# Routing a second expert layer during attention, with scatters to one region per expert

## The chip, the cores and the metric

The kernel runs on one core of a Trainium2 chip. The metric is device time of one execution in microseconds (us); lower is better. The engines of the core are TensorE (PE in the rows), VectorE (DVE), ScalarE (ACT), GpSimd (POOL) and SyncE (SP, which here only issues DMAs). Each works through its own queue in order and waits on semaphores.

## The reference

A block in three parts on 16 sequences of 256 tokens of 128 numbers (4096 tokens): half a mixture-of-experts step, causal attention with 16 heads of 8 and RoPE, and the same mixture-of-experts step with the same weights again. Each part works on normalised rows and adds to `x`:

```
x = x + 0.5 * moe(layernorm(x))
x = x + attention(layernorm(x))
x = x + 0.5 * moe(layernorm(x))

def moe(xt):                       # 4096 x 128, 8 experts, width 512
    G, I = top_k(sigmoid(xt @ Wg), 2)
    y_e  = gelu(xt @ W1[e] + b1[e]) @ W2[e] + b2[e]
    return sum over the two chosen e of G * y_e
```

## The kernel before, in words

Numbers that must keep float32 precision are split into a high and a low float16 half (`xn_hl`, `w1_hl`, `hid_hl`), and a product takes three matrix products.

**An expert layer** (`ffn(k)`, k = 0 and 1) first routes all 4096 tokens: TensorE transposes the normalised rows, makes logits, VectorE finds the two best experts of each token, and a prefix count over all tokens gives each of the 8192 (token, expert) pairs a slot in a list sorted by expert, each expert's part filled up to tiles of 256 slots. The inverse list, from slot to token, comes from 64 one-hot matrix products (`oh_lo`, `oh_hi`). Then a loop runs over 39 tiles (`NJ`) of 256 slots in three rotating buffers. Per tile GpSimd issues two indirect DMAs that gather the rows from `xn_table` in HBM into `xs` (L464); TensorE transposes them (L713) and makes the first products (12 of 256 columns, L724 to L726), ScalarE applies the GELU (L872), VectorE splits the result in halves (L1207, L1209), TensorE makes the second products (24, L738 to L740), VectorE adds the bias into `ys` (L1216). In the first layer SP writes each `ys` to `y_table` in slot order, and attention gathers from there. In the second layer GpSimd scatters `ys` to the tokens' places in `y_table` with two more indirect DMAs per tile (L470), and at the end SP loads `y_table` in token order, VectorE, ScalarE and GpSimd form the weighted sums, and SP stores `x`.

**Attention** is a pipeline of turns (`sequences`, `turn`), one per sequence b, each of 12 steps n. A turn makes the scores of sequence b, the row maxima of b + 1 (VectorE, L949), projections, RoPE and transposes of b + 2, the combination of the first layer's outputs of b + 3 (`combine`) and their gathers for b + 4, and the division, output projection and addition to `x` of b - 1. The code of each engine writes this order out by hand. `statistics` (step 3) takes the statistics of the rows of b + 3 and of the finished rows of b - 2, `deviation_pow` makes mean and deviation of them on GpSimd, and `after` (start of a turn on VectorE) writes the finished rows of b - 3 as halves to `xn_hl` for the second layer. Three further turns after the last sequence only drain this. When all turns are over, the second layer's routing starts.

## Time and profile before

| | us |
|---|---|
| median of 3 runs (lowest, highest) | 864.58 (858.1, 866.16) |
| the profiled execution | 864.32 |
| its span, first to last instruction | 862.5 |
| TensorE, VectorE, GpSimd, ScalarE busy | 626.8, 616.8, 447.8, 364.0 |

Span and busy times come from one profiled execution; its own time lies 1.8 us above its span. A share over the whole span says little here, since the stages have different limits: preparation and first routing to about 95 us, first expert loop to 236, attention to 570, second routing to 627, second expert loop to 832, last sums to the end.

### The profile page before, as it was taken

The numbers are of one execution on the slowest core, as the hardware profiler recorded it, in microseconds if no ns is written. First come the engines' busy times: TensorE is split into PE (matmuls) and PEld (weight loads), VectorE is DVE, ScalarE is ACT, GpSimd is POOL, SyncE is SP. The second block draws the span as 40 slices with busy tenths as digits, with TensorE's granted clock in tenths as the row PEclk, the third lists the DMA queues.
The fourth block names the chain that finished last, engine by engine and source line by source line (L and its number), as shares of the span: only waits on it lengthen the run. The fifth ranks groups of instructions, "written<-read, shape, count | busy, mean of one in ns | idle before, by whom it ended". The sixth has DMA issues, their size and how long they took to land.

```text
span 862.5 us, 19616 instructions
## 1 busy us (share of the span) xinstructions
PE 626.8 (73%) x6653; PEld 425.7 (49%) x6653; DVE 616.8 (72%) x1426; ACT 364.0 (42%) x767; POOL 447.8 (52%) x562
## 2 busy tenths in 40 slices
PE   0401499999717999999999999971187766768830
PEld 0301388888603455554555545450166655656630
DVE  7999378887557588999989998558745544545436
ACT  1630144544302466666766666651033322232214
POOL 5455677777064134343344411211577777777754
PEclk9999999999855699999999999975569999898765
DMA  8060133334210000001001000000011111111229
GB/s 233 1 195 0 35 77 80 87 83 78 46 40 25 2 14 21 20 14 38 14 21 44 14 1 3 25 25 1 6 44 47 53 51 47 53 51 51 53 81 245
DMA packets 48958, 43.52 MB, mean 50 GB/s; under 512 B 6816, under 2 KB 41920, under 8 KB 48864
## 3 DMA queue, kind: packets, MB, share of 16 engines
q0 software_dynamic: 9536, 19.55, 9.6%
q1 hardware_dynamic: 39328, 22.72, 9.3%
q8 instruction: 59, 0.97, 0.5%
q14 instruction: 35, 0.29, 0.1%
HBM read 25.73 MB, written 16.52 MB: 49 GB/s over the span
## 4 chain that ended last, share of the span: by engine, by line
PE 43%; DVE 27%; POOL 14%; issue 8%; DMA 5%; SPq 1%; ACT 1%; DVEq 0%; POOLq 0%; ACTq 0%
POOL y_table L470 7%; POOL xs L464 7%; DVE q_s L949 5%; DVE oh_lo L1163 4%; PE bank L739 4%; PE bank L738 3%; PE bank L543 3%; PE bank L617 3%; PE bank L740 3%; PE bank L724 3%; DMA xs<-xn_table,idx 2%; PE bank L725 2%; PE bank L726 2%; PE bank L567 2%; DVE ln_w L257 2%
## 5 line engine op out<-in xcount | busy, mean ns | idle before, releaser
L872 ACT ACTIVATE hid<-bank,b_c 128x256 f32<-128x256 f32 x312 | 122.5, 475 | 279.6 <-PE bank L726 279.6
L464 POOL DMA_INDIRECT xs<-xn_table,idx x156 | 178.7, 1146 | 57.7 <-issue 38.4
L949 DVE TENSOR_REDUCE q_s<-bank 128x2 f16<-128x512 f32 (+1 forms) x192 | 128.7, 692 | 26.0 <-PE bank L552 16.4
L738 PE MATMUL bank<-w_hl,hid_hl 128*128 x624 | 133.8, 235 | 8.5 <-DVE ys L1216 7.5
L789 ACT ACTIVATE hid<-bank 128x512 f32<-128x512 f32 x192 | 113.1, 595 | 56.1 <-PE bank L540 30.3
L739 PE MATMUL bank<-w_hl,hid_hl 128*128 x624 | 132.2, 235 | 0.1
L740 PE MATMUL bank<-w_hl,hid_hl 128*128 x624 | 131.6, 234 | 0.0
L1200 DVE COPY xT<-bank 128x512 f16<-128x512 f16 x78 | 33.1, 425 | 125.9 <-PE bank L713 125.9
L1209 DVE TENSOR_TENSOR hid_hl<-hid,hid_hl 128x1024 f16<-128x1024 f32 x78 | 95.5, 1225 | 2.7
L724 PE MATMUL bank<-xT,w_hl 128*128 128x256 f16 x312 | 93.5, 300 | 5.2 <-DVE xT L1200 5.1
L725 PE MATMUL bank<-xT,w_hl 128*128 128x256 f16 x312 | 93.0, 298 | 0.0
L470 POOL DMA_INDIRECT y_table<-ys,idx x78 | 80.0, 1025 | 24.9 <-issue 21.3
L726 PE MATMUL bank<-xT,w_hl 128*128 128x256 f16 x312 | 92.3, 296 | 0.0
L426 POOL DMA_INDIRECT yg<-y_table,pos_u x64 | 62.8, 981 | 40.8 <-DMA y_table<-ys 23.3
L738 PEld LDWEIGHTS bank<-w_hl,hid_hl 128*128 128x128 f16 x624 | 64.9, 104 | 17.3 <-issue 13.3
L713 PE MATMUL bank<-ident_h,xs 128*128 128x128 f16 x312 | 32.8, 232 | 52.8 <-DMA xs<-xn_table,idx 52.7
L445 POOL COPY v_ext<-v_tmp 128x128 f32<-128x128 f32 x32 | 9.4, 319 | 113.3 <-PE bank L571 110.4
L739 PEld LDWEIGHTS bank<-w_hl,hid_hl 128*128 128x128 f16 x624 | 64.8, 104 | 7.0 <-issue 0.4
L740 PEld LDWEIGHTS bank<-w_hl,hid_hl 128*128 128x128 f16 x624 | 65.8, 105 | 0.0
L1207 DVE CAST hid_hl<-hid 128x1024 f16<-128x1024 f32 x78 | 54.8, 703 | 0.7 <-ACT hid L872 0.5
L713 PEld LDWEIGHTS bank<-ident_h,xs 128*128 128x128 f16 x312 | 23.1, 103 | 63.1 <-DMA xs<-xn_table,idx 49.8
L457 POOL TENSOR_TENSOR oh_hi<-oh_hi,pow_c 128x624 bf16<-128x624 bf16 x16 | 27.0, 1686 | 50.6 <-DVE oh_lo L1163 50.6
(208 smaller groups left out, 1409.5 us busy)
## 6 DMA issues: line engine op xcount, KB each, us to landing
y_table<-ys SPq DMA_DIRECT2D x39, 128.0 KB, 1.8
xn_table<-xn_hl SPq DMA_DIRECT2D x8, 512.0 KB, 5.0
w_hl<-y_table SPq DMA_DIRECT2D x16, 256.0 KB, 5.0
xs<-xn_table,idx POOLq DMA_INDIRECT x156, 2.7
x<-in_L_attn_x SPq DMA_DIRECT2D x4, 512.0 KB, 6.5
stage<-in_L_ffn_W SPq DMA_DIRECT2D x2, 1024.0 KB, 6.9
out<-x SPq DMA_DIRECT2D x8, 256.0 KB, 4.0
y_table<-ys,idx POOLq DMA_INDIRECT x78
```

Of the source, the lines that this page charges most:

```text
L464: pool.indirect_dma_start(out=xs[:, u, h, :], out_offset=None, in_=xn_table, in_offset=Offset(ap=idx[:, j, 0, h:h + 1], axis=0)).then_inc( ...
L470: pool.indirect_dma_start(out=y_table, out_offset=Offset(ap=idx[:, j, 1, h:h + 1], axis=0), in_=ys[:, u, h, :], in_offset=None).then_inc(f ...
L724: pe.matmul(dst, w[0], xT[:, u, 0, :], start=True, stop=False)
L725: pe.matmul(dst, w[0], xT[:, u, 1, :], start=False, stop=False)
L726: ins = pe.matmul(dst, w[1], xT[:, u, 0, :], start=False, stop=True)
L738: pe.matmul(dst, hh[0], w[0], start=(ft == 0), stop=False)
L739: pe.matmul(dst, hh[0], w[1], start=False, stop=False)
L740: ins = pe.matmul(dst, hh[1], w[0], start=False, stop=(ft == FT - 1))
L789: act.activation(pr[:, j % 2, part, :], bank[2 + n % 2][:, :], ACT.Exp, scale=SC).then_inc(at["exp"], 1)
L872: ins = act.activation(hid[:, u, ft, :], bank[2 * u + ft // 2][:, (ft % 2) * TILE:(ft % 2 + 1) * TILE], ACT.Gelu_apprx_tanh, bias=b1_c[:, ...
L949: dve.tensor_reduce(dst, bank[n % 2][:, :].rearrange("p (g k) -> p g k", g=ng), AX.X, ALU.max, negate=True).then_inc(at["max"], 1)
L1209: dve.tensor_tensor(hid_hl[:, u, 1, :, :], hid[:, u, :, :], hid_hl[:, u, 0, :, :], ALU.subtract).then_inc(f["hs"], 1)
```

## The change

**Routing while attention runs.** The second layer's routing is cut into chunks (two sequences each, the last four one each) and written into the turns. The turn of sequence b handles the finished rows of b - 2: ScalarE writes the normalised rows (`rows_out`, step 0) and their high half (step 2), GpSimd the low half (`low_rows`), TensorE transposes them (step 7), ScalarE copies the transposes back (step 9), TensorE makes the logits (step 10), VectorE takes them out of PSUM (`evacuate`, step 11). `after` is gone; `statistics` moves from step 3 to step 6. `route` is a chunk's choice of experts and its places in five stages: an even turn has stages 0 and 1 (steps 2 and 4), the next odd turn stages 2, 3 and 4 (steps 0, 2 and 11); the last two turns have all five. The running counts per expert come from the chunk before, so a place in the expert's own region is known at once.

**One region per expert.** `region` in HBM has 4352 rows for each expert; a row holds the two halves and one word, the place of its output in `y_table`. GpSimd scatters the rows of a sequence with four indirect DMAs (`send`), SP having copied them in SBUF for the second expert. After the last turn come the rest of the routing, the tile tables (`tables`), and blank rows behind each expert's last row (SP). The inverse list and its one-hot products are gone from the second layer.

**The second expert loop.** SP loads each tile with one plain DMA from a row number in a register; GpSimd only scatters `ys`; VectorE makes the scatter's places from the word in each row (`index`, two operations per tile). The last loads of `y_table` read 2 KB per partition in one piece instead of four of 512 B. In the queues:

VectorE, end of an odd turn of attention, before (`q_s<-bank` is a maximum, `hid_hl<-bank` the copy of transposed queries and keys):

```order
L1032 TENSOR_TENSOR q_s<-rot,q_s 128x16x8 [waits at_hi]
L1033 TENSOR_TENSOR k_s<-rot,k_s 128x16x8
L949 TENSOR_REDUCE q_s<-bank 128x4 [waits at_S]
L1032 TENSOR_TENSOR q_s<-rot,q_s 128x16x8 [waits at_hi]
L1033 TENSOR_TENSOR k_s<-rot,k_s 128x16x8
L949 TENSOR_REDUCE q_s<-bank 128x2 [waits at_S] x2
L1071 COPY hid_hl<-bank 128x4x128 [waits at_S,at_ST,at_qkT]
L1071 COPY hid_hl<-bank 128x4x128
```

and in the changed kernel:

```order
L1187 TENSOR_REDUCE q_s<-bank 128x4 [waits at_S]
L1384 TENSOR_TENSOR q_s<-rot,q_s 128x16x8 [waits at_hi]
L1385 TENSOR_TENSOR k_s<-rot,k_s 128x16x8
L1187 TENSOR_REDUCE q_s<-bank 128x2 [waits at_S] x2
L1216 TENSOR_SCALAR lg<-bank 128x16 [waits rt_lgt]
L1273 TENSOR_TENSOR cum<-bank,base_c 128x8x4 [waits rt_posm]
L1276 TENSOR_TENSOR tot<-oh,cum 128x64 [waits s_dve]
L1279 TENSOR_REDUCE pos<-tot 128x2x4 [waits s_dve]
L1281 CAST slab<-pos 128x2x4 [waits s_dve]
L1422 COPY hid_hl<-bank 128x4x128 [waits at_S,at_ST,at_qkT]
L1422 COPY hid_hl<-bank 128x4x128
```

The evacuation of the logits and the four operations of stage 4 stand between the last maximum and the copies.

TensorE, steps 10 and 11 of the same turn, before (`hid_hl` are queries and keys; the last row begins the transposes of the next queries and keys):

```order
L543 MATMUL bank<-hid_hl 128x256
L552 MATMUL bank<-hid_hl 128x256
L526 MATMUL bank<-mask_kq,ident_b 128x2x128 [waits at_exp]
L533 MATMUL bank<-mask_qk,ident_b 128x2x128 [waits at_max]
L543 MATMUL bank<-hid_hl 128x256
L552 MATMUL bank<-hid_hl 128x256
L543 MATMUL bank<-hid_hl 128x256
L552 MATMUL bank<-hid_hl 128x256
L630 MATMUL bank<-ident_h,q_s 128x128 [waits at_lo]
```

and in the changed kernel (`md`, `sc` are a chunk's choices and running counts, `wg_hl` the router's weights, `xnT` the transposed rows):

```order
L672 MATMUL bank<-hid_hl 128x256
L681 MATMUL bank<-hid_hl 128x256
L760 MATMUL bank<-md,below 128x32 [waits rt_posc,rt_memb,rt_Tc]
L761 MATMUL bank<-sc,ones_h 128x32
L747 MATMUL bank<-wg_hl,xnT 128x8 [waits rt_Tc]
L748 MATMUL bank<-wg_hl,xnT 128x8
L749 MATMUL bank<-wg_hl,xnT 128x8
L747 MATMUL bank<-wg_hl,xnT 128x8
L748 MATMUL bank<-wg_hl,xnT 128x8
L749 MATMUL bank<-wg_hl,xnT 128x8
L655 MATMUL bank<-mask_kq,ident_b 128x2x128 [waits at_exp]
L662 MATMUL bank<-mask_qk,ident_b 128x2x128 [waits at_max]
```

The places of the chunk and the logits come between the two steps, behind a wait for ScalarE's copy of the transposed rows (`rt_Tc`).

GpSimd in a turn of attention that has both, before (`v_ext` are the values of a coming sequence, `yg` the gathers, `ln_s` the first operation of `deviation_pow`):

```order
L445 COPY v_ext<-v_tmp 128x16x8 [waits at_vtmp,at_PV]
L445 COPY v_ext<-v_tmp 128x16x8
L426 DMA yg<-y_table,pos_u 128x128 [waits at_stats]
L426 DMA yg<-y_table,pos_u 128x128 x3
L291 TENSOR_TENSOR ln_s<-stats 128x4 [waits at_dev,at_stats]
```

and in the changed kernel:

```order
L569 COPY v_ext<-v_tmp 128x16x8 [waits at_vtmp,at_PV]
L569 COPY v_ext<-v_tmp 128x16x8
L547 DMA yg<-y_table,pos_u 128x128 [waits at_stats]
L547 DMA yg<-y_table,pos_u 128x128 x3
L530 TENSOR_TENSOR slab<-xo,slab 128x2x128 [waits rt_high]
L538 DMA region<-slab 34816x258 [waits rt_copy,rt_posc]
L538 DMA region<-slab 34816x258 x3
L366 TENSOR_TENSOR ln_s<-stats 128x4 [waits at_dev,at_stats]
L367 TENSOR_TENSOR ln_s<-stats 128x4
```

The low half (from `xo`) and the four scatters into `region` stand between the gathers and the deviation.

The diff, cut to its core:

```diff
+        CHUNKS = [(i, 2) for i in range(0, B - 4, 2)] + [(i, 1) for i in range(B - 4, B)]
+        LAST = len(CHUNKS) - 1
+        assert CH // 2 == 4
+
+        region = nc.dram_tensor("region", [NROW, RW], F16, kind="Internal").ap()
...
+        def steps_of(b):
+
+
+            table = {}
+            if 4 <= b < B - 2 and b % 2 == 0:
+                table = {2: ((b - 4) // 2, 0), 4: ((b - 4) // 2, 1)}
+            elif 4 <= b < B - 2:
+                table = {0: ((b - 5) // 2, 2), 2: ((b - 5) // 2, 3), 11: ((b - 5) // 2, 4)}
+            elif b in (B - 2, B - 1):
+                c = B // 2 - 3 + b - (B - 2)
+                table = {0: (c, 0), 2: (c, 1), 4: (c, 2), 6: (c, 3), 11: (c, 4)}
+            return table
+
+        def sent_in(b):
+
+            if b < B - 2:
+                return [b - 6] if b >= 6 else []
+            return [2 * b - (B + 4), 2 * b - (B + 3)]
...
+            for i in range(B):
+                sp.wait_ge(rt["split"], i + 1)
+                if i > 0:
+                    sp.wait_ge(rt["copy"], 16 * i)
+                sp.dma_start(xr[:, 1, 2 * i:2 * i + 2, 0:2 * D], xr[:, 0, 2 * i:2 * i + 2, 0:2 * D]).then_inc(rt["copy"], 16)
...
+            sp.wait_ge(rt["blank"], 1)
+            for e in range(E):
+                r = sp.value_load(blank_row[0:1, e:e + 1], min_val=0, max_val=NROW - TILE)
+                sp.dma_start(region[bass.ds(r, TILE), :].rearrange("(p s) w -> p (s w)", p=P), blank).then_inc(rt["blanked"], 16)
+            sp.wait_ge(rt["blanked"], 16 * E)
+            sp.wait_ge(rt["sent0"], 16 * NT)
+            sp.wait_ge(rt["sent1"], 16 * NT)
+            sp.wait_ge(rt["row0"], 1)
+            for j in range(NJ):
+                u = j % 3
+                r = sp.value_load(row0[0:1, j:j + 1], min_val=0, max_val=NROW - TILE)
+                if j >= 3:
+                    sp.wait_ge(f["rows_in"], j - 2)
+                    sp.wait_ge(f["yi"], j - 2)
+                sp.dma_start(xs[:, u, :, :], region[bass.ds(r, TILE), :].rearrange("(s p) w -> p s w", p=P)).then_inc(f["got"][u], 16)
...
+                def low_rows(i):
+                    ts = slice(2 * i, 2 * i + 2)
+                    pool.wait_ge(rt["high"], i + 1)
+                    pool.tensor_tensor(xr[:, 0, ts, D:2 * D], xo[:, :, :], xr[:, 0, ts, 0:D], ALU.subtract).then_inc(rt["split"], 1)
+
+                def send(i):
+                    c = i // 2 if i < B - 4 else i - (B // 2 - 2)
+                    pool.wait_ge(rt["posc"], c + 1)
+                    pool.wait_ge(rt["copy"], 16 * (i + 1))
+                    for t in (2 * i, 2 * i + 1):
+                        for kk in range(TOPK):
+                            pool.indirect_dma_start(out=region, out_offset=Offset(ap=pos2_u[:, kk, t:t + 1], axis=0),
+                                                    in_=xr[:, kk, t, :], in_offset=None).then_inc(rt[f"sent{kk}"], 16)
 
...
                     rows()
-                    if not idle(b):
+                    if has(-2):
+                        low_rows(b - 2)
+                    for m, i in enumerate(sent_in(b)):
+                        if m == 1:
+                            deviations()
+                        send(i)
+                    if len(sent_in(b)) < 2:
                         deviations()
                     if has(2):
                         wait(pool, "PV", 4 * (b + 1))
@@ -447,38 +571,43 @@
                 for u in range(3):
...
+                send(B - 4)
+                deviate(B, B % 2)
+                for i in range(B - 3, B):
+                    send(i)
...
                 def scatter(j, u):
+                    pool.wait_ge(f["yi"], j + 1)
                     pool.wait_ge(f["y"], j + 1)
                     for h in range(SUB):
-                        pool.indirect_dma_start(out=y_table, out_offset=Offset(ap=idx[:, j, 1, h:h + 1], axis=0),
+                        pool.indirect_dma_start(out=y_table, out_offset=Offset(ap=yi[:, j, h:h + 1], axis=0),
                                                 in_=ys[:, u, h, :], in_offset=None).then_inc(f["put"][u], 16)
 
                 for j in range(NJ):
                     i, u = divmod(j, 3)
+                    if k > 0:
+                        scatter(j, u)
+                        continue
...
+                def rows_turned(i):
+
+
...
+                    for t in range(2):
+                        for h in range(2):
+                            ins = pe.transpose(row_bank(i)[:, :].bitcast(F16)[:, (2 * t + h) * P:(2 * t + h + 1) * P],
+                                               xr[:, 0, 2 * i + t, h * D:(h + 1) * D], ident_h[:, :])
+                    ins.then_inc(rt["T"], 1)
+
+                def logits_of(i):
+                    pe.wait_ge(rt["Tc"], i + 1)
+                    for t in range(2):
+                        dst = row_bank(i)[:, 2 * P + t * E:2 * P + (t + 1) * E]
+                        pe.matmul(dst, xnT[:, 0, t, 0, :], wg_hl[:, 0, :], start=True, stop=False)
+                        pe.matmul(dst, xnT[:, 0, t, 1, :], wg_hl[:, 0, :], start=False, stop=False)
+                        ins = pe.matmul(dst, xnT[:, 0, t, 0, :], wg_hl[:, 1, :], start=False, stop=True)
+                    ins.then_inc(rt["lgt"], 1)
+
+                def positions(c):
+
+
+                    t = chunk(c)[1]
+                    dst = place_bank(c)[:, 320:320 + E * t]
+                    pe.wait_ge(rt["memb"], c + 1)
+                    if c > 0:
+                        pe.wait_ge(rt["posc"], c)
+                    pe.matmul(dst, below[:, :], counts(md, c)[:, :, 1:t + 1], start=True, stop=False)
+                    pe.matmul(dst, ones_h[:, :], counts(sc, c)[:, :, 0:t], start=False, stop=True).then_inc(rt["posm"], 1)
+
...
+                            rows_turned(b - 2)
+                        if has(-2) and n == 10:
+                            pe.wait_ge(rt["Tc"], b - 1)
+                            if 11 in todo:
+                                positions(todo[11][0])
...
+                        if b >= 2:
+                            pe.wait_ge(rt["lgc"], b - 1)
+                        if 11 in todo:
+                            pe.wait_ge(rt["posc"], todo[11][0] + 1)
...
+                def rows_out(i):
+                    act.wait_ge(at["dev"], i + 5)
+                    if i > 0:
+                        act.wait_ge(rt["split"], i)
+                    for t in range(2):
+                        ins = act.activation(xo[:, t, :], x[:, 2 * i + t, :], ACT.Identity, bias=shift_s[:, i % 2, 2 + t:3 + t],
+                                             scale=rstd_s[:, i % 2, 2 + t:3 + t])
+                    ins.then_inc(rt["xo"], 1)
+
+                def high_rows(i):
+                    act.wait_ge(rt["xo"], i + 1)
+                    act.activation(xr[:, 0, 2 * i:2 * i + 2, 0:D], xo[:, :, :], ACT.Copy).then_inc(rt["high"], 1)
...
+                def rows_back(i):
+                    act.wait_ge(rt["T"], i + 1)
+                    if i > 0:
+                        act.wait_ge(rt["lgt"], i)
+                    act.activation(xnT[:, 0, 0:2, :, :].rearrange("p a b c -> p (a b c)"), row_bank(i)[:, :].bitcast(F16)[:, 0:4 * P],
...
+                        if has(-2) and n == 0:
+                            rows_out(b - 2)
+                        if has(-2) and n == 2:
+                            high_rows(b - 2)
+                        if has(-2) and n == 9:
+                            rows_back(b - 2)
...
-                    if has(-2):
-                        dve.wait_ge(at["xadd"], b - 1)
-                    for n, k in ((0, 3), (2, -2)):
+                    if has(-1):
+                        dve.wait_ge(at["xadd"], b)
+                    for n, k in ((0, 3), (2, -1)):
                         for t in range(2):
...
+                def evacuate(i):
+                    dve.wait_ge(rt["lgt"], i + 1)
+                    dve.tensor_scalar(lg[:, 2 * i:2 * i + 2, :].rearrange("p t e -> p (t e)"), row_bank(i)[:, 2 * P:2 * P + 2 * E], SAT, None,
+                                      ALU.min).then_inc(rt["lgc"], 1)
...
+                def route(c, stage):
+                    ts, tn = chunk(c)
+                    m, run = counts(md, c), counts(sc, c)
+                    if stage == 0:
+                        dve.wait_ge(rt["lgc"], sum(CHUNKS[c]))
+                        best(lg, 0, ts, tn)
+                    elif stage == 1:
...
+                            dve.wait_ge(rt["const"], 1)
+                        first_of(1, ts, tn)
+                        st.did(dve.tensor_tensor(m[:, :, 1:tn + 1].rearrange("p e t -> p t e"), oh[:, 0, ts, :], oh[:, 1, ts, :], ALU.add))
+                        st.wait()
+                        st.did(dve.tensor_tensor_scan(run.rearrange("p e t -> p (e t)"), (keep5 if tn == 4 else keep3)[:, :, :]
...
+                        st.wait()
+                        dve.nop().then_inc(rt["memb"], 1)
+                    else:
...
+                        dve.wait_ge(rt["posm"], c + 1)
+                        st.did(dve.tensor_tensor(q, place_bank(c)[:, 320:320 + E * tn].rearrange("p (e t) -> p e t", e=E),
+                                                 base_c[:, :].unsqueeze(2).broadcast_to([P, E, tn]), ALU.add))
+                        st.wait()
...
+                        st.did(dve.tensor_reduce(pos[:, :, ts], part, AX.X, ALU.add))
+                        st.wait()
+                        dve.tensor_copy(pos2_u[:, :, ts], pos[:, :, ts]).then_inc(rt["posc"], 1)
...
+                    todo = steps_of(b)
...
+                        if (has(3) or has(-1)) and n == 6:
+                            statistics(b, 1 - par, has)
...
+                        if has(-2) and n == 11:
+                            evacuate(b - 2)
+                        if n in todo:
+                            route(*todo[n])
...
+                low_rows(B - 2)
+                for stage in range(4):
+                    route(LAST - 2, stage)
+                divide(B)
+                route(LAST - 2, 4)
+                evacuate(B - 2)
+                route(LAST - 1, 0)
+                add_out(B)
+                statistics(B, 1 - B % 2, lambda k: k == -1)
+                for stage in range(1, 5):
+                    route(LAST - 1, stage)
+                low_rows(B - 1)
+                evacuate(B - 1)
+                for stage in range(5):
+                    route(LAST, stage)
+                tables()
...
+                def index(j, u):
+                    dve.wait_ge(f["got"][u], 16 * (j // 3 + 1))
+                    for h in range(SUB):
+                        ins = dve.tensor_scalar(yi[:, j, h:h + 1], xs[:, u, h, 2 * D:RW].bitcast(I32), valid[:, j, h:h + 1], pad[:, j, h:h + 1],
+                                                ALU.mult, ALU.add)
+                    ins.then_inc(f["yi"], 1)
```

## Rows read from the trace of the kernel before

**Rows 1.** Line 724 in the first, then the second expert loop: nanoseconds, first and last start.
```profile
L724 PE MATMUL bank<-xT,w_hl x156: 272/273/421, 97.6 to 224.2; 128*128 128x256 f16 x156
...
L724 PE MATMUL bank<-xT,w_hl x156: 272/273/421, 627.0 to 820.6; 128*128 128x256 f16 x156
```

**Rows 2.** Line 1216, the output tile, in the first, then the second loop.
```profile
L1216 DVE TENSOR_TENSOR ys<-bank,b_r x39: 415/417/425, 111.2 to 235.6; 128x256 f32<-128x256 f32 x39
...
L1216 DVE TENSOR_TENSOR ys<-bank,b_r x39: 416/423/425, 640.4 to 831.8; 128x256 f32<-128x256 f32 x39
```

**Rows 3.** Windows: us; busy PE, PEld, DVE, ACT, POOL (count); granted clock; DMA share, GB/s.
```profile
110.00:180.00 70.00, 69.58 (x871) 61.72 (x869) 56.21 (x87) 33.23 (x86) 54.20 (x43) 1.00 0.33 82
280.00:297.00 17.00, 16.68 (x116) 8.00 (x114) 8.39 (x20) 7.05 (x13) 2.50 (x9) 0.57 0.02 5
420.00:500.00 80.00, 78.78 (x868) 40.59 (x866) 73.52 (x205) 54.26 (x108) 30.31 (x68) 1.00 0.09 22
680.00:760.00 80.00, 56.51 (x592) 46.97 (x590) 39.07 (x61) 23.55 (x60) 61.73 (x61) 0.91 0.18 51
```

**Rows 4.** GpSimd in order of time, second loop: start, us, idle before.
```profile
631.59 0.94 POOL L464 DMA_INDIRECT xs<-xn_table,idx  x1 [0.30 <-issue]
...
635.73 1.62 POOL L464 DMA_INDIRECT xs<-xn_table,idx  x1 [0.30 <-issue]
```

**Rows 5.** VectorE in order of time, attention: three turn starts, then one turn.
```profile
281.60 0.59 DVE L1042 TENSOR_SCALAR xa<-x,mean_s,rstd_s 128x128 f32<-128x128 f32 x2
...
303.93 0.59 DVE L1042 TENSOR_SCALAR xa<-x,mean_s,rstd_s 128x128 f32<-128x128 f32 x2
...
321.83 0.59 DVE L1042 TENSOR_SCALAR xa<-x,mean_s,rstd_s 128x128 f32<-128x128 f32 x2
...
447.68 0.60 DVE L986 TENSOR_SCALAR xo<-x,mean_s,rstd_s 128x128 f32<-128x128 f32 x2
...
454.60 0.87 DVE L974 BATCH_NORM_STATS2 stats<-x 128x6 f32<-128x128 f32 x4
```

**Rows 6.** Chain of waits, the turn from 446.7: start, us, what.
```profile
446.66 0.61 PE bank L641 x8
...
456.43 0.65 DVE q_s L949
...
462.95 0.28 PE bank L533
```

**Rows 7.** TensorE in order of time, from attention's end to the second loop.
```profile
566.54 0.66 PE L596 MATMUL bank<-ident,o_sb 128*128 128x128 f32 x4 [0.72 <-ACT o_sb L828]
...
569.45 1.22 PE L622 MATMUL bank<-w_o,attT 128*128 128x128 f32 x4 [0.47 <-ACT attT L797]
...
626.98 0.39 PE L724 MATMUL bank<-xT,w_hl 128*128 128x256 f16 x1 [0.87 <-DVE xT L1200]
```

**Rows 8.** VectorE in order of time: dependent operations on few elements.
```profile
619.32 0.56 DVE L1177 SCALAR_TENSOR_TENSOR code_f<-code_f,exp_f 1x13 f32<-1x13 f32 x3
```

**Rows 9.** DMA issues: count, KB each, median us from issue to landing.
```profile
y_table<-ys SPq DMA_DIRECT2D x39, 128.0 KB, 1.8
...
xs<-xn_table,idx POOLq DMA_INDIRECT x156, 2.7
```

**Rows 10.** ScalarE in order of time, the same turn.
```profile
461.82 0.58 ACT L789 ACTIVATE hid<-bank 128x512 f32<-128x512 f32 x1
...
464.59 1.09 ACT L818 ACTIVATE hid_hl<-bank 128x512 f16<-128x512 f16 x2 [0.41 <-PE bank L632]
```

**Rows 11.** GpSimd in order of time, the same turn.
```profile
448.16 0.60 POOL L445 COPY v_ext<-v_tmp 128x128 f32<-128x128 f32 x2 [7.59 <-PE bank L571]
...
455.56 0.20 POOL L291 TENSOR_TENSOR ln_s<-stats 128x4 f32<-128x4 f32 x1 [1.79 <-DVE stats L974]
...
457.42 1.04 POOL L299 TENSOR_TENSOR rstd_s<-ln_s,small 128x4 f32<-128x4 f32 x1
```

**Rows 12.** VectorE in order of time, the last sums.
```profile
844.43 12.14 DVE L1248 SCALAR_TENSOR_TENSOR x<-w_hl,gate,x 128x128 f32<-128x128 f32 x24 [0.67 <-DMA w_hl<-y_table]
```

393 lines of the change are left out of this document (280 added, 113 removed).

## The prediction

> **What bounds the kernel now.** I read the table of windows first, then the two expert loops against each other, then the chain of waits inside one attention turn.
>
> The two expert loops run the same 39 tiles of the same matrix products, at different speeds. From its first product to its last `ys` the first takes 97.6 to 236.0 (235.6 + 0.42), 138.4 us; the second 627.0 to 832.2, 205.2 us [rows 1, 2]. In the first TensorE is busy 69.6 of 70 us, with GpSimd at 54.2; in the second TensorE has 56.5 of 80 and GpSimd 61.7 [rows 3]. The reason is GpSimd's queue: an indirect DMA holds it 0.94 us with 0.30 us of issue ahead of it, so the second loop's four per tile cost 5.0 us [rows 4]; its products, four of L724 per tile, advance (820.6 - 627.0) / 38.75 = 5.0 us per tile [rows 1]. That loop is bound by GpSimd, the first by TensorE.
>
> In attention a full turn lasts 17.9 us (303.93 to 321.83) [rows 5]. The chain of waits shows two halves: on TensorE without a hole from the transposes at 446.7 to 456.4, then on VectorE (maxima, RoPE) to 462.95, then TensorE again [rows 6]. Work added to VectorE is hidden in the first half and paid in the second.
>
> Between attention and the second loop nearly all is serial: the last output projection ends at 570.67, the first product of the loop starts at 626.98 [rows 7].
>
> **The second loop.** Gathers go, scatters stay: two indirect DMAs per tile in place of four. Alone, 2 x 1.24 = 2.5 us; at the mean of the first loop (54.2 us / 43 = 1.26, with 0.30 of issue) 2 x 1.56 = 3.1 us, just under the 3.2 us per tile that TensorE needs there (871 matmuls in 70 us, 40 per tile) [rows 3, 4]. So the loop becomes the first loop again. New on VectorE are two `index` operations per tile, about 0.2 us each by the small dependent ones [rows 8]: 56.2 us / 21.8 tiles = 2.6 becomes 3.0, still under 3.2. New on SP is the plain load, 128 KB in about 1.8 us by the nearest one, asked for three tiles (9 us) ahead [rows 9]. With three engines so near 3.2 I add 3 us for slips: 141.4, a gain of 63.8. Ends: 136 (its slow start shortened) and 160 (below).
>
> Here a rule of the Trainium skill speaks against the change. The trace has indirect DMAs of 1.62 us in place of 0.94, as at 635.73, where VectorE's two-input subtraction of the halves runs [rows 4]. The skill's page "GPSIMD Engine Reference" (section Specifications) says that GpSimd's SBUF interfaces are shared with VectorE and contend with instructions of two SBUF inputs. By that rule alone every scatter would cost 1.92 us with its issue and a tile 3.84; by the mean row of the first loop it costs 1.56. The first loop has the same subtraction and two indirect DMAs per tile too, so I take its mean.
>
> **The attention turns.** Removed from VectorE: `after`, 447.68 to about 449.0, 1.3 us [rows 5]. It lies in TensorE's half, so its end is worth nothing. Moved: the four statistics, 0.8 us to the next start [rows 5], go from step 3 (TensorE's half) behind step 6 (VectorE's half): +0.8 in every turn.
>
> Added in sequence order: ScalarE makes the normalised rows (steps 0, 2), GpSimd their low half, TensorE transposes them at step 7, ScalarE copies them back at step 9, TensorE waits for that copy and makes logits at step 10, VectorE evacuates at step 11 before the query transposes may start. ScalarE's exponential of step 9 starts at 461.82 [rows 10]; 0.8 + 0.1 later it ends at 463.3. The copy back (0.55, half of the 1.09 of the like pair) ends at 463.85, the logits near 464.2; TensorE's scores of step 11 then start, which were let go at 462.95 and with the statistics at 463.75 [rows 6, 10]: +0.45. The evacuation adds 0.2. ScalarE's steps 0 and 2 (two rows and a cast, together as many columns as that copy; 0.9 us with their fixed parts, an estimate) fall among exponentials that TensorE awaits two steps later: 0.2. An even turn: 0.8 + 0.45 + 0.2 + 0.2 = 1.65. An odd turn also runs stage 4 of the route (four dependent operations, 0.85) before the transposes: 2.5. The other 14 route operations lie in steps 0 to 4, covered by what `after` and the statistics left; without that cover they would cost 14 x 0.2 per two turns, 1.4 per turn.
>
> Sum: ten turns at a mean of 2.07 (20.7), two with rows but no route (3.3), the last two, without rotation or without maxima, 1.4 each (2.8), the first turns 2.2 (a deviation that moves from VectorE to GpSimd behind gathers; statistics): 29 us. Ends: 10 if only VectorE's net work counts (per two turns 18 route operations of 0.2 and two evacuations, less two times 1.3: 0.7 a turn), 69 if all of it is in sequence (0.8 + 1.5 ScalarE + 0.6 TensorE + 2.0 VectorE = 4.9 a turn). I take 29, as the chain row decides which half a piece falls into.
>
> GpSimd gets four scatters per turn. Its turn: `v_ext` 0.6, four gathers 5.0, low half about 0.6, four scatters 5.0, deviation 2.9 + 0.4 for two more operations [rows 4, 11]: 14.5 of 20. The deviation ends near 16.4 (statistics at 13.0) and is wanted at the next turn's start: 3.5 us spare, so no cost. The rule above would add 8 x 0.68 = 5.4 and fill the turn in the six turns that hold gathers and scatters.
>
> **Between attention and the loop.** Old clock of the trace, from the last copy of the attention sums, 566.5. VectorE now has 14 route operations of 0.2 before the division: +2.0. The projection ends at 573.0 instead of 570.7 (the logits lie between), addition and statistics 573.9, deviation on GpSimd 3.3: 577.2. Rows, transposes, logits and the route of the last sequence take about 7.7 (585), but GpSimd must send three sequences after the deviation: 12 x 1.25 = 15.0, to 592.2; the last one starts at 591.0 and lands 2.7 later, 593.7 [rows 9]. Eight blank blocks go out meanwhile on SP, from 585 on: 0 if hidden, 5.8 more if each waits for the other's 1.8 to land (599.5); I take 0. Tile load 0.4 + 1.9: 596; transposes 0.6, as the four at 566.54, and 0.87 of waiting for their copy, as ahead of 626.98 [rows 7]: 597.5, and with 1 us for handovers 598.5. Against 626.98: -28.5. Ends -33 and -20.
>
> **The end.** After the last `ys` everything stays but the layout of the y loads (2 KB per partition in one piece). VectorE's sums there take 0.5 us each, 24 in 12.14 [rows 12], so faster loads help the first two chunks only: -1, ends -3 and +2.
>
> **Sum.** The profiled execution took 864.3 us (span 862.5), the median of the runs is 864.6. 864.3 + 29 - 28.5 - 63.8 - 1 = 800.
>
> **Rivals.** (a) The turn pays its additions in sequence: 4.9 x 14 = 69 in place of 29, **840**. For it: TensorE waits in order, and a late copy on ScalarE holds all behind it. Against it: VectorE's and ScalarE's holes in rows 5, 6 and 10. (b) The scatters bound the second loop at 1.92 each: 39 x 3.84 + 10 to fill and drain = 160 in place of 141.4, **818**. (c) The loop doesn't run ahead: SP's loads arrive so late that a tile still takes 5.0 us; the loop gains nothing, **864**. It would need 15 us from wait to landing; the rows show 1.8 to 2.7. (d) Slower: TensorE's clock falls in attention, because it now waits in each turn. The turn from 281.60 took 22.3 us, with a mean granted clock of 0.57 (1.2 GHz for most of it) from 280 to 297 [rows 3, 5]. With 16 us of it at the low level and the rest at full, the low level stretches work 1.4 times, a turn to 24.7: + 6.8 x 14 = 95, **895**. It decides from about 10 of 14 turns at the low level (64 us). Against it: 78.8 us busy of 80 at 1.00 in the turns now; the added waits are some tenths of a microsecond.
>
> **How the numbers follow.** Forecast 0.66, (a) 0.15, (b) 0.11, (c) 0.02, (d) 0.03, others 0.03. Lowest: attention 10, loop 136, -33, -3: 864.3 + 10 - 33 - 69.2 - 3 = 769, all at once, so I end the range at 780; it goes up to (a), 840. One per cent, 8.6 us, is what this measurement tells from nothing; (d) and half of (c) lie above it: faster 0.95, same 0.02, slower 0.03.
>
> **What would show it.** Right: second loop 138 to 146 us with TensorE busy above 95%; turns of 19.3 to 20.6 us; first product 26 to 30 us sooner after the last attention copy; GpSimd back to back at the end of attention. Wrong: turns over 21 us (then see which semaphore TensorE waits for at step 10), scatters of 1.6 us and more all through the loop, blank blocks that land after the last scatter, or a granted clock of 0.5 inside attention.

## The result, and the profile after

The changed kernel takes 797.82 us in the median of four runs (796.46 to 801.62), the kernel before 863.46 (858.1 to 866.16); the ratio is 0.9254, with a 95% interval of 0.9197 to 0.9311. Forecast were 800, from 780 to 840. The profiled execution took 801.62, its span is 799.9. In four stages, forecast and measured against the span before (862.5):

| stage | forecast | measured |
|---|---|---|
| attention, to the last copy of its sums (566.49 before, 596.27 after) | +29 | +29.8 |
| from there to the loop's first product (60.5 before, 34.8 after) | -28.5 | -25.7 |
| second loop, first product to last `ys` (205.2 before, 137.1 after) | -63.8 | -68.2 |
| from there to the end (30.3 before, 31.8 after) | -1 | +1.5 |

The total is nearer than its parts, and inside attention the parts are further off still. In the series of six runs below, a run more than 1.5% above the fastest of its kernel counts as slow and is left out of the ratios, though not of the medians (two runs of the changed kernel, one of a later one).

**The second loop.** The first products of the loop in the changed kernel (nanoseconds, first and last start), which answer to [rows 1]:

```profile
L925 PE MATMUL bank<-xT,w_hl x156: 272/273/422, 631.0 to 757.0; 128*128 128x256 f16 x156
```

its output tiles, which answer to [rows 2]:

```profile
L1595 DVE TENSOR_TENSOR ys<-bank,b_r x39: 415/417/427, 644.4 to 767.7; 128x256 f32<-128x256 f32 x39
```

one stretch of it (us; busy PE, PEld, DVE, ACT, POOL; granted clock; DMA share, GB/s), which answers to the last row of [rows 3]:

```profile
680.00:740.00 60.00, 59.73 (x752) 53.20 (x750) 55.26 (x114) 29.77 (x76) 48.52 (x38) 1.00 0.30 84
```

and the group of its scatters (busy time, mean ns, idle time before them):

```profile
L600 POOL DMA_INDIRECT y_table<-ys,slab x78 | 100.4, 1287 | 48.6 <-DVE slab L1569 24.6 <-issue 22.6 <-DVE ys L1595 1.4
```

TensorE is busy 59.73 of 60 us, as in the first loop. GpSimd's queue is as full: 38 scatters hold it 48.52 us, and their issue, 38 x 0.30, makes it 59.9. Over the whole loop a scatter takes 1.287 us in the mean, so two of them with their issue are 3.2 us per tile, what TensorE needs at full clock; the 137.1 / 39 = 3.5 us of the whole loop hold its slow start and end. From 650 to 760 us VectorE, which fills the output buffers, never waits for a scatter to land: GpSimd keeps up, with nothing to spare.

**The turns.** VectorE in order of time: the starts of turns 0 and 1, then of 8, 9 and 10 with the division of turn 8 (L1347, L1352); they answer to [rows 5]:

```profile
279.81 0.59 DVE L1394 TENSOR_SCALAR xa<-x,mean_s,rstd_s 128x128 f32<-128x128 f32 x2
...
300.58 0.59 DVE L1394 TENSOR_SCALAR xa<-x,mean_s,rstd_s 128x128 f32<-128x128 f32 x2
...
436.83 0.59 DVE L1394 TENSOR_SCALAR xa<-x,mean_s,rstd_s 128x128 f32<-128x128 f32 x2
...
440.75 0.36 DVE L1347 RECIPROCAL den<-bank 128x32 f32<-128x32 f32 x1 [1.01 <-PE bank L708]
441.14 0.61 DVE L1352 TENSOR_TENSOR att<-bank,den 128x64 f32<-128x64 f32 x4
...
456.11 0.59 DVE L1394 TENSOR_SCALAR xa<-x,mean_s,rstd_s 128x128 f32<-128x128 f32 x2
...
476.63 0.59 DVE L1394 TENSOR_SCALAR xa<-x,mean_s,rstd_s 128x128 f32<-128x128 f32 x2
```

Turn 8, an even one, takes 19.28 us, turn 9 20.52 (the odd turns 5, 7 and 11 take 19.96, 20.91 and 20.54); 17.9 before. From 441.14 to 456.11 the view lists no idle time of VectorE, so what stands there should be paid at whatever step (tested below). A window of turn 0, which answers to the second of [rows 3]:

```profile
280.00:297.00 17.00, 15.87 (x137) 7.05 (x137) 9.90 (x25) 9.04 (x18) 3.87 (x12) 0.78 0.05 13
```

**The last two turns.** TensorE in order of time, at the end of turn 14 and the start of turn 15:

```profile
573.01 0.61 PE L827 MATMUL bank<-ident_h,q_s 128*128 128x128 f16 x8 [2.07 <-DVE slab L1281]
...
575.27 0.60 PE L669 MATMUL bank<-hid_hl 32*128 32x128 f16 x4 [0.72 <-ACT hid_hl L1057]
```

two windows there:

```profile
565.00:573.00 8.00, 5.42 (x78) 2.41 (x71) 6.44 (x21) 3.89 (x7) 6.23 (x15) 1.00 0.08 27
573.00:597.00 24.00, 21.40 (x155) 9.98 (x158) 6.58 (x34) 12.31 (x23) 15.12 (x24) 0.52 0.12 40
```

and ScalarE's last two copies of attention sums, which end turns 14 and 15:

```profile
574.60 0.60 ACT L1061 ACTIVATE o_sb<-bank 128x512 f32<-128x512 f32 x1
...
595.67 0.60 ACT L1061 ACTIVATE o_sb<-bank 128x512 f32<-128x512 f32 x1 [0.41 <-PE bank L700]
```

TensorE waits 2.07 us for the last operation of stage 4, then 0.72 for a copy, and from there it runs at 1.2 GHz for nearly all of turn 15 (granted clock 0.52) though it is busy 21.4 of 24 us. Turn 15 takes 21.07 us (595.67 - 574.60), 12.68 before (553.21 to 565.89).

**Between attention and the loop.** GpSimd in order of time, the last deviation, the first and the last of the scatters behind it:

```profile
603.28 0.20 POOL L366 TENSOR_TENSOR ln_s<-stats 128x4 f32<-128x4 f32 x1 [3.89 <-DVE stats L1212]
...
607.13 1.07 POOL L538 DMA_INDIRECT region<-slab  x1 [0.52 <-issue]
...
621.13 0.95 POOL L538 DMA_INDIRECT region<-slab  x1 [0.30 <-issue]
```

and the chain of waits to the first product, which answers to the last row of [rows 7]:

```profile
614.75 0.59 SPq L424
...
623.87 2.67 DMA region<-slab
...
627.26 2.27 DMA xs<-region
...
631.05 0.39 PE bank L925
```

GpSimd waits 3.89 us for the last statistics, then sends twelve scatters in a row; the last is out at 622.08. Meanwhile SP sends the eight blank blocks one after another from 614.75 on, reading a row number (L424) and issuing a DMA for each; that takes until 623.87, 1.14 us per block. The last of them is the last thing to land (623.87 + 2.67), then come the tile's load and the first product.

**The end.** VectorE's last sums, which answer to [rows 12]:

```profile
777.98 13.78 DVE L1630 SCALAR_TENSOR_TENSOR x<-w_hl,gate,x 128x128 f32<-128x128 f32 x28 [1.07 <-DMA w_hl<-y_table]
```

the time from issue to landing of the stores of the result, after:

```profile
DMA to landing us min/median/max: 2.3/3.7/6.9
```

and before:

```profile
DMA to landing us min/median/max: 2.3/4.0/4.4
```

VectorE's sums end 23.6 us after the last `ys` (777.98 + 13.78 - 768.1), 24.4 before [rows 2, 12]; but a store takes up to 6.9 us to land in place of 4.4. The loads of `y_table` in one piece take 5.3 us to land in the median, 5.0 before.

### The profile page after: what moved, and what is told of

The parts are those of the page before. It is cut to its first block, busy times and chain, and to the rows that moved or that the text cites. A ratio compares the mean times of both kernels' runs of the same rounds, so it can differ in the third digit from the quotient of the medians.

```text
span 799.9 us, 20206 instructions
## 1 busy us (share of the span) xinstructions
PE 591.1 (74%) x6573; PEld 406.0 (51%) x6606; DVE 608.0 (76%) x1514; ACT 376.7 (47%) x823; POOL 458.1 (57%) x623
## 4 chain that ended last, share of the span: by engine, by line
PE 51%; DVE 28%; issue 7%; ACT 4%; DMA 3%; POOL 3%; SPq 1%; DVEq 0%; POOLq 0%; ACTq 0%
PE bank L940 6%; DVE q_s L1187 5%; PE bank L939 5%; PE bank L925 5%; PE bank L927 5%; PE bank L926 5%; PE bank L941 4%; DVE slab L1528 3%; PE bank L914 2%; PE bank L672 2%; PE bank L696 2%; PE bank L796 2%; DVE rot L1378 2%; DVE stage L1374 2%; DVE stats L1212 2%
## 5 line engine op out<-in xcount | busy, mean ns | idle before, releaser
L1187 DVE TENSOR_REDUCE q_s<-bank 128x2 f16<-128x512 f32 (+1 forms) x192 | 131.5, 693 | 35.2 <-PE bank L678 19.1
L939 PE MATMUL bank<-w_hl,hid_hl 128*128 x624 | 123.8, 224 | 8.6 <-DVE ys L1595 7.5
L600 POOL DMA_INDIRECT y_table<-ys,slab x78 | 100.4, 1287 | 48.6 <-DVE slab L1569 24.6
L940 PE MATMUL bank<-w_hl,hid_hl 128*128 x624 | 121.6, 224 | 0.3
L941 PE MATMUL bank<-w_hl,hid_hl 128*128 x624 | 120.4, 222 | 0.0
L593 POOL DMA_INDIRECT xs<-xn_table,idx x78 | 95.1, 1220 | 30.4 <-issue 16.5
L1588 DVE TENSOR_TENSOR hid_hl<-hid,hid_hl 128x1024 f16<-128x1024 f32 x78 | 95.6, 1225 | 2.7
L925 PE MATMUL bank<-xT,w_hl 128*128 128x256 f16 x312 | 88.6, 284 | 5.0 <-DVE xT L1579 5.0
L926 PE MATMUL bank<-xT,w_hl 128*128 128x256 f16 x312 | 88.6, 284 | 0.0
L927 PE MATMUL bank<-xT,w_hl 128*128 128x256 f16 x312 | 88.6, 284 | 0.0
L538 POOL DMA_INDIRECT region<-slab x64 | 62.8, 981 | 18.8 <-issue 18.8
L939 PEld LDWEIGHTS bank<-w_hl,hid_hl 128*128 128x128 f16 x624 | 61.5, 99 | 14.9 <-issue 12.5
L940 PEld LDWEIGHTS bank<-w_hl,hid_hl 128*128 128x128 f16 x624 | 61.5, 99 | 8.7 <-issue 1.4
L941 PEld LDWEIGHTS bank<-w_hl,hid_hl 128*128 128x128 f16 x624 | 62.1, 100 | 0.0
L1586 DVE CAST hid_hl<-hid 128x1024 f16<-128x1024 f32 x78 | 54.3, 696 | 0.3
L672 PE MATMUL bank<-hid_hl 32*128 32x256 f16 x256 | 51.7, 283 | 0.0
L681 PE MATMUL bank<-hid_hl 24*128 24x256 f16 x256 | 51.2, 280 | 0.0
```

Of the source, the lines that this page charges most:

```text
L593: pool.indirect_dma_start(out=xs[:, u, h, 0:2 * D], out_offset=None, in_=xn_table, in_offset=Offset(ap=idx[:, j, 0, h:h + 1], axis=0)).the ...
L600: pool.indirect_dma_start(out=y_table, out_offset=Offset(ap=yi[:, j, h:h + 1], axis=0), in_=ys[:, u, h, :], in_offset=None).then_inc(f["pu ...
L925: pe.matmul(dst, w[0], xT[:, u, 0, :], start=True, stop=False)
L926: pe.matmul(dst, w[0], xT[:, u, 1, :], start=False, stop=False)
L927: ins = pe.matmul(dst, w[1], xT[:, u, 0, :], start=False, stop=True)
L939: pe.matmul(dst, hh[0], w[0], start=(ft == 0), stop=False)
```

## The experiments

The first eight ran once each, beside single runs of the kernel before (856.3 and 862.8 us); the last four were timed in five rounds. "Changed kernel" is the one of the prediction.

**One and two more indirect DMAs per tile** (the second with `range(2)`):

```diff
                     if k > 0:
+                        for h in range(1):
+                            if i > 0:
+                                pool.wait_ge(f["more"][u], 16 * i)
+                            pool.indirect_dma_start(out=xnT[:, 1, 2 * u + h, :, :].rearrange("p a b -> p (a b)"), out_offset=None, in_=xn_table,
+                                                    in_offset=Offset(ap=idx[:, j, 0, h:h + 1], axis=0)).then_inc(f["more"][u], 16)
                         scatter(j, u)
...
```

> One more indirect DMA per tile in the second loop: a gather from xn_table into a buffer that nobody reads, ahead of the tile's two scatters. All else as in the changed kernel. Queue theory (the loop runs at the slower of TensorE, 3.5 us per tile, and GpSimd's queue, 1.29 us per indirect DMA): 3 x 1.29 = 3.9 us per tile, first product to last ys 39 x 3.9 + 3 = 151 to 158 us in place of 137.1, TensorE busy about 90%, total near 816. Rival, lateness theory (the old loop was slow since rows came late through gathers, and what nobody waits for costs nothing): 137 us, total near 798.

> Two more indirect DMAs per tile in the second loop, the same two gathers per tile as in the kernel before, but into a buffer that nobody reads; the tile itself still comes by the plain load. Queue theory: 4 x 1.27 = 5.1 us per tile, 198 to 207 us from first product to last ys, as in the kernel before (205.2); total near 862. Lateness theory: 137 us, total near 798.

Measured: 832.97 and 885.08 us; from first product to last `ys` 169.8 and 215.1 us. GpSimd's groups in the loop, with one more DMA:

```profile
L601 POOL DMA_INDIRECT y_table<-ys,slab x78 | 87.9, 1127 | 44.1 <-issue 22.9 <-DVE slab L1577 20.6 <-DVE ys L1603 0.6
L610 POOL DMA_INDIRECT xnT<-xn_table,idx x39 | 43.0, 1102 | 11.9 <-issue 11.9
```

with two more:

```profile
L601 POOL DMA_INDIRECT y_table<-ys,slab x78 | 93.0, 1192 | 43.3 <-issue 22.3 <-DVE slab L1577 21.0
L610 POOL DMA_INDIRECT xnT<-xn_table,idx x78 | 77.6, 995 | 23.8 <-issue 23.5 <-DVE ys L1603 0.3
```

and a window of the loop with one more, then with two more:

```profile
680.00:740.00 60.00, 49.23 (x563) 42.52 (x561) 41.69 (x84) 21.93 (x56) 47.20 (x43) 0.94 0.30 79
...
680.00:740.00 60.00, 42.39 (x444) 36.49 (x442) 32.74 (x66) 17.27 (x44) 46.78 (x44) 0.89 0.29 73
```

DMAs whose data no tile uses slow the loop, and by what they take in the queue: GpSimd held the loop before, not the lateness of its rows. Now VectorE waits for scatters of earlier tiles to land before it may write `ys`, 25.4 us with one more DMA (650 to 760) and 64.1 with two more (650 to 800), where the changed kernel has no such wait. The expectation was too low, since 1.29 was the hold without the 0.30 of issue. With one more DMA the mean is (87.9 + 43.0) / 117 = 1.12, with the issue 4.26 per tile, times 39 is 166 us; with two more (93.0 + 77.6) / 156 = 1.09, 5.57 per tile, 217 us. A third DMA per tile costs 33 us: the changed loop has no room for it.

**Stage 4 taken apart**, three of its four operations moved to step 0 of the next turn; TensorE then waits for the first alone:

```diff
...
-                table = {0: ((b - 5) // 2, 2), 2: ((b - 5) // 2, 3), 11: ((b - 5) // 2, 4)}
+                table = {0: [((b - 5) // 2, 2)], 2: [((b - 5) // 2, 3)], 11: [((b - 5) // 2, 4)]}
...
+                table[0] = [(c, 5)] + table.get(0, [])
...
-                            pe.wait_ge(rt["posc"], todo[11][0] + 1)
+                            pe.wait_ge(rt["posq"], todo[11][0][0] + 1)
...
```

> Of the four operations of stage 4 only the first, which empties the PSUM bank, stays at step 11; the other three stand at step 0 of the next turn. Theory of the halves (a piece counts only in VectorE's half): odd turns 5 to 13 shorter by 0.65 us each (TensorE's wait ahead of the query transposes from 0.84 to about 0.2), even turns unchanged at 19.3; turn 14's wait from 2.07 to 1.4; attention 3 to 5 us shorter, more if the clock then stays up in turn 15. Rival (the turn pays pieces in sequence wherever they stand): the even turns grow by what the odd ones lose, attention within 1 us.

Measured: 796.96 us. VectorE's starts of turns 8, 9 and 10:

```profile
435.86 0.59 DVE L1401 TENSOR_SCALAR xa<-x,mean_s,rstd_s 128x128 f32<-128x128 f32 x2
...
455.19 0.60 DVE L1401 TENSOR_SCALAR xa<-x,mean_s,rstd_s 128x128 f32<-128x128 f32 x2
...
474.95 0.59 DVE L1401 TENSOR_SCALAR xa<-x,mean_s,rstd_s 128x128 f32<-128x128 f32 x2
```

Turn 9 takes 19.76 us (20.52 before the move), turn 8 19.33 (19.28). So the operations cost their whole length at step 11 and 0.05 us at step 0, ahead of the division, where VectorE waits about 1 us for TensorE (440.75 above). Attention ended 4.0 us sooner; turn 15 still took 20.84.

**Ten products at the end of turn 14:**

```diff
+                    if b == B - 2:
+                        for m in range(10):
+                            pe.matmul(bank[7][:, :], ident_b[:, :], mask_kq[:, :, :], start=True, stop=True, skip_group_check=True)
                     if maxima:
                         pe.wait_ge(at["max"], 12 * (b + 2))
```

> Ten products of 512 columns into an unused PSUM bank ahead of TensorE's wait of 2.07 us at the end of turn 14; their results are not used. Theory (the clock falls to 1.2 GHz in turn 15 because of the wait at the end of turn 14): the granted clock stays at 1.00 until the last scores, the last attention-sum copy ends near 589 in place of 596.3, total 6 to 8 us less. Rival (it falls because turns 14 and 15 hold less work for TensorE, with or without that wait): clock 0.5 from about 575 on as now, the copy within 1 us of 596.

Measured: 793.93 us; 4.6 us of the difference to the profile after lie ahead of attention. A window of turn 15:

```profile
571.00:585.00 14.00, 11.99 (x130) 5.95 (x130) 4.67 (x24) 10.78 (x23) 9.06 (x18) 1.00 0.13 40
```

and the last two copies:

```profile
571.11 0.59 ACT L1064 ACTIVATE o_sb<-bank 128x512 f32<-128x512 f32 x1
...
584.94 0.58 ACT L1064 ACTIVATE o_sb<-bank 128x512 f32<-128x512 f32 x1
```

The clock stays at 1.00 and turn 15 takes 13.83 us. Of the 7.2 us, 2.0 come back behind attention (36.8 us to the first product in place of 34.8): GpSimd is now back to back from 584.2 on, and the last deviation starts behind its scatters at 594.1 instead of waiting for the statistics. But the fall is not certain without the products: of nine profiles without them five have a turn 15 of 20.8 to 21.1 us, four (both kernels with more DMAs among them, the same code up to there) 13.7 to 14.0. With them all three have 13.8 to 13.9, which three draws could also give by chance. Timed:

> The ten products at the end of turn 14 again, timed. Theory (the clock falls behind turn 14 in most executions of the changed kernel, and the fall costs 7 us of which about 2 come back in the tail, where GpSimd's scatters then wait for nothing): median 4 to 6 us under the changed kernel's. Rival (the fall is a chance of a few executions): medians within 2 us.

Measured: 796.9 us (793.54 to 798.99, six runs; ratio 0.9247, 0.9211 to 0.9283). For the kernel it is to be set against:

> The changed kernel itself, timed beside the next three: 796 to 802 us. Its turn 15 lasts about 21 us if TensorE's clock has fallen behind turn 14, about 13.8 if it has come back.

Measured: 800.03 us (791.13 to 804.69, six runs; ratio 0.926, 0.9212 to 0.9308). The medians differ by 3.1 us; the ratios differ by 0.0013, or 1.1 us of the 861 that the kernel before took beside them, and their intervals overlap. So the theory's 4 to 6 us did not come, and the rival's 2 cannot be told from nothing. In the profile of this series (803.72 us) turn 15 took 20.81 us, a sixth fall in ten. That the low clock is what lengthens turn 15 is shown; how often it falls, and what the ten products save in the median, is not settled.

**No scatters in the turns:**

```diff
         def sent_in(b):
-            if b < B - 2:
-                return [b - 6] if b >= 6 else []
-            return [2 * b - (B + 4), 2 * b - (B + 3)]
+            return []
...
-                send(B - 4)
...
-                for i in range(B - 3, B):
+                for i in range(B):
                     send(i)
```

> No scatter of rows is sent during the attention turns; after the last deviation GpSimd sends all 64 in a row (now 12 of them). Theory (the turns' scatters are hidden in GpSimd's queue): the turns keep their lengths (even 19.3, odd 20.5 with the route), the tail grows by 52 x 1.26 = 65.5 us, total near 863. Rival (the scatters slow the turns that hold them, as VectorE shares with GpSimd): the odd turns 7, 9 and 11 come down from 20.5 to 20.9 to the 19.96 of turn 5, which sends nothing, the even ones from 19.28 at most to 19.0; total near 858.

Measured: 857.56 us. VectorE's starts of turns 8, 9 and 10:

```profile
433.72 0.59 DVE L1391 TENSOR_SCALAR xa<-x,mean_s,rstd_s 128x128 f32<-128x128 f32 x2
...
452.97 0.59 DVE L1391 TENSOR_SCALAR xa<-x,mean_s,rstd_s 128x128 f32<-128x128 f32 x2
...
473.49 0.59 DVE L1391 TENSOR_SCALAR xa<-x,mean_s,rstd_s 128x128 f32<-128x128 f32 x2
```

19.25 and 20.52 us: the turns 0 to 11 keep their lengths to 0.03 (turn 12 is 0.06 shorter, turn 14 by the copies 0.2), and the first product comes 97.4 us after the last copy (34.8), 62.6 more. The scatters in the turns are nearly free. By the rule of the Trainium skill that the prediction weighed ("GPSIMD Engine Reference", section Specifications) they might have cost VectorE time; the trace does not agree for these DMAs. It agrees for GpSimd's one two-input operation there, L530: beside it (443.42 to 444.09) the four operations of the combination take 1.61 us, without it 1.25. VectorE in turns 8 and 9 of the changed kernel:

```profile
443.54 1.61 DVE L1199 SCALAR_TENSOR_TENSOR x<-yg,gate,x 128x128 f32<-128x128 f32 x4
...
464.26 1.25 DVE L1199 SCALAR_TENSOR_TENSOR x<-yg,gate,x 128x128 f32<-128x128 f32 x4
```

and GpSimd in turn 8:

```profile
443.42 0.67 POOL L530 TENSOR_TENSOR slab<-xo,slab 128x256 f16<-128x256 f32 x1
```

**Statistics of b + 3 back to step 3:**

```diff
...
-                        if (has(3) or has(-1)) and n == 6:
-                            statistics(b, 1 - par, has)
+                        if has(-1) and n == 6:
+                            statistics(b, 1 - par, has, ((2, -1),))
...
                             combine(b + 3, 1 - par, pair(3))
+                            statistics(b, 1 - par, has, ((0, 3),), not has(-1))
```

> The statistics of the rows of b + 3 go back to step 3, behind their combination; those of b - 1 stay at step 6. Theory of the halves: 0.43 us less in VectorE's half of every turn that has both: turns 1 to 12 shorter by about 0.4 each, attention 5 us shorter. Rival (by now VectorE has no room in the first half either, or another wait takes over): turns within 0.1 us of those of the changed kernel.

Measured: 789.43 us. VectorE's starts of turns 0 and 1, then 8, 9 and 10:

```profile
279.94 0.59 DVE L1395 TENSOR_SCALAR xa<-x,mean_s,rstd_s 128x128 f32<-128x128 f32 x2
...
297.32 0.59 DVE L1395 TENSOR_SCALAR xa<-x,mean_s,rstd_s 128x128 f32<-128x128 f32 x2
...
432.30 0.59 DVE L1395 TENSOR_SCALAR xa<-x,mean_s,rstd_s 128x128 f32<-128x128 f32 x2
...
451.56 0.59 DVE L1395 TENSOR_SCALAR xa<-x,mean_s,rstd_s 128x128 f32<-128x128 f32 x2
...
472.08 0.60 DVE L1395 TENSOR_SCALAR xa<-x,mean_s,rstd_s 128x128 f32<-128x128 f32 x2
```

and a window of turn 0:

```profile
280.00:297.00 17.00, 16.23 (x171) 7.93 (x170) 13.29 (x35) 11.31 (x23) 2.84 (x11) 0.97 0.01 1
```

Both theories hold, each in its turns. Turns 1 to 3, without a route, are 0.38 to 0.39 us shorter; from turn 4 on, with it, 19.26 and 20.52 as in the changed kernel: there VectorE's first half is full. What neither expected is turn 0: 17.38 us, in the changed kernel 20.77. From 280 to 297 the granted clock is 0.97 (0.57 in [rows 3]). The two kernels below that make the same move have 17.37 and 17.36 there; without it, turn 0 took 20.75 to 23.24 in nine profiles.

**36 products behind the last routing product:**

```diff
+                for m in range(36):
+                    pe.matmul(bank[7][:, :], ident_b[:, :], mask_kq[:, :, :], start=True, stop=True, skip_group_check=True)
```

> 36 products of 512 columns into an unused PSUM bank stand behind TensorE's last routing product (613.3), so that it has work until the loop's first tile is there; results not used. Theory (the low clock at the loop's start costs time: 631 to 641.7 at 1.2 GHz): the first products run at full clock and the loop takes 132 to 134 us in place of 137.1. Rival (the start is a chain through ScalarE and VectorE, the clock there costs nothing): 136.5 to 137.5 us; first product within 0.5 us of 34.8 after the last attention copy in both.

Measured: 805.5 us, the loop 137.8. TensorE's products and the first tile's transposes:

```profile
615.50 10.75 PE L849 MATMUL bank<-mask_kq,ident_b 128*128 128x512 bf16 x36
632.21 0.59 PE L916 MATMUL bank<-ident_h,xs 128*128 128x128 f16 x4 [5.96 <-DMA xs<-region]
```

They ended 6 us before the tile came, and the loop began at 1.2 GHz as before, so this run decides nothing; the last kernel below does it over.

**Four of the eight blank blocks from ScalarE's queue:**

```diff
-            for e in range(E):
+            for e in range(0, E, 2):
                 r = sp.value_load(blank_row[0:1, e:e + 1], min_val=0, max_val=NROW - TILE)
...
+                act.wait_ge(rt["blank"], 1)
+                for e in range(1, E, 2):
+                    r = act.value_load(blank_row[0:1, e:e + 1], min_val=0, max_val=NROW - TILE)
+                    act.dma_start(region[bass.ds(r, TILE), :].rearrange("(p s) w -> p (s w)", p=P), blank).then_inc(rt["blanked"], 16)
```

> Four of the eight blank blocks are written from ScalarE's queue in place of SP's. Theory (the blanks land last: the last one goes out at 623.9 and lands 2.7 later, 626.55): they land near 622 to 623, the last scatter (out at 621.1, 2.6 to land) decides, first product 1.5 to 2.8 us sooner than 34.8 after the last attention copy. Rival (the scatters and their landing decide already): within 0.5 us of 34.8.

Measured: 803.65 us; the first product 34.3 us after the last copy, 0.5 sooner: the rival's number. The chain of waits at that place:

```profile
622.16 4.79 DMA region<-slab
...
627.80 2.29 DMA xs<-region
```

The blanks were out by 621.0, and now the last scatter decides, which takes 4.79 us to land. So the blanks did decide before, as the theory had it, and a later landing took the gain.

**Both moves on VectorE, and all together.** Without any added product:

> Both moves of VectorE's work, without any product added: three operations of stage 4 to step 0 of the next turn, and the statistics of b + 3 back to step 3. From the single runs: 4 odd turns x 0.75 and turns 1 to 3 x 0.38, 4.1 us, and up to 0.6 at turn 14: median 3 to 5 us under the changed kernel's. Rival (the gains sit in turns that then wait elsewhere): within 1.5 us.

Measured: 787.92 us (782.51 to 795.24, six runs; ratio 0.9146, 0.9098 to 0.9194), 9.8 us under the changed kernel by the ratios, more than either side expected, and the intervals do not overlap. In the profile turn 0 at full clock takes 3.4 us less, and turn 15 took 13.97 without any product. With the ten products, and 56 behind the last routing product:

> Both moves, the ten products at the end of turn 14, and 56 products behind the last routing product (36 ended 6 us before the first tile, and the clock had fallen again). Theory (the clock at the loop's start costs time): full clock from the first product of the loop, which then takes 132 to 134 us in place of 137; with turn 15 at 13.8 us the median is 11 to 15 us under the changed kernel's, near 785. Rival (the loop's head is a chain through other engines): loop 136.5 to 137.5, total 7 to 10 us under.

Measured: 781.4 us (779.03 to 787.88, six runs; ratio 0.9094, 0.9052 to 0.9136). The first tile's transposes:

```profile
613.72 0.38 PE L924 MATMUL bank<-ident_h,xs 128*128 128x128 f16 x4 [0.52 <-DMA xs<-region]
```

and a window at the loop's head:

```profile
614.00:618.00 4.00, 2.40 (x24) 1.94 (x23) 1.81 (x7) 1.34 (x4) 0.00 (x0) 1.00 0.36 91
```

The loop now starts at 2.4 GHz and takes 131.9 us, as the theory had it to 0.1. This is the fastest kernel of the study, 14.3 us under the changed one by the ratios (11 to 15 expected). Its interval overlaps with that of the kernel without added products, so what these save in the total is not settled; in the profiles the loop is 2.8 us shorter (131.9 for 134.7).

## Why the prediction was right, and where it was not

**The second loop** was right in its mechanism: rows by plain load leave two scatters per tile, TensorE is the bound, and the experiment with more DMAs gives the loop back to GpSimd. The term was 4.3 us too large in time (141.4 for 137.1): the 3 us added for slips were not needed. But "just under" was closer than it sounds, as GpSimd's queue is full too. The loop's length goes with TensorE's clock at its start and end (the last kernel shows it for the start). In the eleven profiles without more DMAs it takes 131.9 us at a mean granted clock of 1.00, 133.5 at 0.99 (two), 134.7 and 134.8 at 0.97, 136.5 and 137.1 at 0.95, 137.7 to 138.5 at 0.93 (four).

**The full turns.** The ten turns 4 to 13 cost 18.6 us by the copies of the sums, forecast 20.7; even ones +1.4 (1.65), odd ones +2.6 (2.5). The sizes came out, one reason did not. Stage 4 costs what it was put at (0.85 for four operations; 0.76 came back for the three that were moved). But the step "the other 14 route operations lie in steps 0 to 4, covered" failed: with them VectorE is busy without a hole from the division on, so that the statistics cost the same at step 3 as at step 6. Beside turn 3, which has no route (19.11), turn 8 is 0.2 us longer and turn 9 1.4, of which stage 4 is 0.85. The cover that is left lies ahead of the division. Of rival (a) that much is true. The terms for ScalarE's copies and the evacuation were not tested one by one.

**The first turns** were put at +2.2 and came out at -2.6 us (to the copy of turn 1): turn 0 runs at 1.2 GHz for a shorter time (clock 0.78 from 280 to 297 in the profile after, 0.57 before). The term was reckoned from VectorE and GpSimd and was missed in sign. The clock goes with it: in the statistics' experiment turn 0 lost 3.4 us, of which the move itself explains 0.4. Why the clock comes back sooner is open. Turns 2 and 3, with rows but no route, cost 2.4 (3.3).

**The last two turns** were put at 2.8 and cost 11.4: 3.0 in turn 14, where TensorE waits for stage 4, and 8.4 in turn 15, 7.2 of them by the clock. This is rival (d), in one turn of this profile instead of fourteen; it was put aside because "the added waits are some tenths of a microsecond", and the one at the end of turn 14 is 2.07. The first turns missed by 4.8 us on one side, the last two by 8.6 on the other, and turns 2 to 13 by 3.0, so that the 29 for attention owes more to chance than to its working.

**Between attention and the loop** the working held to the last scatter, out 24.9 us after the last copy (forecast 24.5), with GpSimd back to back over twelve scatters. The step that failed is the blanks at 0: all is landed at 30.3 where 27.2 was forecast. The prediction reckoned only with their landing; SP's own 1.14 us per block makes the last one go out 1.8 us after the last scatter. Where four of them went out from another queue, a scatter took their place, with 4.79 us to land in place of 2.7; why it takes longer there is open.

**The end** missed by 2.5 us: with the y loads in larger pieces the sums end 0.7 us nearer to the last `ys`, though a load lands no sooner, and the stores land up to 2.5 us later than before. Why is open; no experiment was made on it.

Rivals (b) and (c) did not come: scatters at 1.29 in the mean and not 1.62 each, and loads in time. Of the prediction's own signs, the loop (137.1 for 138 to 146), the first product (25.7 sooner for 26 to 30) and turn 7 (20.91 for at most 20.6) lie just outside, and two signs of being wrong came: blank blocks that land last, and a granted clock of 0.5 inside attention. The total of 800 held by misses that cancelled: attention 0.8 and the stretch to the loop 2.8 too low, the loop 4.4 too high, the end 2.5 too low.

## What to carry to other kernels

When an indirect DMA per tile is replaced by a plain load, count what is left in the issuing queue, issue time included, against the engine that is to become the bound: here both came out full, and with one DMA more half of the loop's gain is gone. In a pipeline written by hand, look for where the engine that closes the turn still has idle time, and put each added operation there rather than at the step that produces its input: three operations moved by one step were worth 0.76 us in every other turn. Before adding up microseconds in a stage with little work for TensorE (the first and last turns, the head of a loop), read its granted clock: there it decided more than the operations did.
